# Self-attention projections as three products of high and low parts

**Trace summary.** The page is one execution under the profiler, slowest core; times in us unless marked ns, Lnnn a source line. Parts: engine busy times, 40 slices in busy tenths (PEclk is TensorE's granted clock), DMA queues, the critical chain, the costliest instruction groups (busy, mean ns, idle before and its releaser), DMA issues. The chain is left out here.

```text
span 3160.1 us, 47605 instructions
## 1 busy us (share of the span) xinstructions
PE 2821.2 (89%) x15658; PEld 1970.7 (62%) x15658; DVE 1567.6 (50%) x2755; ACT 1248.5 (40%) x2778; POOL 1109.1 (35%) x1023
## 2 busy tenths in 40 slices
PE   7987989995699698799989979999998889999997
PEld 3553444434587345488868857777777736777762
DVE  3475437755211237578754348888884350111115
ACT  2462425562111146456642246666663202222220
POOL 2352235661110225255534434444442012222216
PEclk9899999997799789999999989999999889999998
DMA  2332433301797333256656643344331109999986
GB/s 90 74 88 97 157 95 73 80 12 32 249 323 246 107 73 89 74 200 226 235 203 210 202 180 154 146 165 166 148 150 70 49 1 333 348 342 349 343 275 208
DMA packets 320540, 526.47 MB, mean 167 GB/s; under 512 B 35778, under 2 KB 169282, under 8 KB 312228
## 3 DMA queue, kind: packets, MB, share of 16 engines
q1 hardware_dynamic: 292004, 453.61, 43.8%
q0 software_dynamic: 13440, 44.05, 4.5%
q10 hardware_dynamic: 14976, 27.27, 2.4%
HBM read 369.52 MB, written 130.02 MB: 158 GB/s over the span
## 5 line engine op out<-in xcount | busy, mean ns | idle before, releaser
L1741 PE MATMUL ps<-moe_blocks_xgt,moe_blocks_w 128*128 128x128 f32 (+1 forms) x3072 | 363.0, 277 | 7.3 <-DMA moe_blocks_b1s<-rb_cols 4.3
L2639 POOL TENSOR_TENSOR normed<-normed,xa_core_rinv 128x257 f32<-128x257 f32 (+1 forms) x256 | 260.7, 1041 | 283.5 <-DVE xa_core_rinv L2572 283.5
L1741 PEld LDWEIGHTS ps<-moe_blocks_xgt,moe_blocks_w 128*128 128x128 f32 (+1 forms) x3072 | 349.9, 184 | 12.2 <-issue 10.6
L1812 DVE COPY moe_blocks_y<-ps 128x512 f32<-128x512 f32 x104 | 71.9, 692 | 456.1 <-PE ps L1723 456.1
L1723 PE MATMUL ps<-moe_blocks_w,moe_blocks_ht 128*128 128x512 f32 (+1 forms) x624 | 284.9, 593 | 0.0
L2619 ACT ACTIVATE normed<-normed,xa_core_nmax,xa_rq 128x257 f32<-128x257 f32 (+1 forms) x256 | 206.4, 808 | 186.7 <-DVE xa_core_nmax L2581 186.7
L550 POOL TENSOR_TENSOR sa_w<-sa_w,sa_core_rinv 128x256 f32<-128x256 f32 (+3 forms) x128 | 159.3, 1254 | 237.1 <-DVE sa_core_rinv L497 237.1
L1689 POOL COPY moe_blocks_idx<-moe_index 128x1 uint32 (+1 forms) x104 | 19.2, 184 | 563.6 <-PE ps L1714 437.6
L2264 POOL TENSOR_TENSOR normed<-normed 128x512 f32<-128x512 f32 x96 | 150.4, 1567 | 129.1 <-DVE normed L2217 129.1
L1762 ACT ACTIVATE moe_blocks_xgt<-ps 128x512 f32<-128x512 f32 x104 | 62.1, 597 | 304.1 <-PE ps L1714 304.1
L787 DVE TENSOR_REDUCE xa_nmax<-ps 128x1 f32<-128x1024 f32 x128 | 149.1, 1216 | 55.7 <-PE ps L778 55.7
(11 more groups left out here) (330 smaller groups left out, 6520.8 us busy)
## 6 DMA issues: line engine op xcount, KB each, us to landing
moe_blocks_w<-L_ffn_rw SPq DMA_DIRECT2D x80, 704.0 KB
moe_blocks_w<-L_ffn_rw SPq DMA_DIRECT2D x80, 512.0 KB
moe_blocks_w<-L_ffn_w SPq DMA_DIRECT2D x24, 1408.0 KB
k_parts<-xa_kq_parts SPq DMA_DIRECT2D x64, 512.0 KB, 3.0
v_parts<-xa_v_parts SPq DMA_DIRECT2D x128, 256.0 KB, 2.7
xa_core_k<-k_parts SPq DMA_DIRECT2D x32, 1024.0 KB
xa_core_v<-v_parts SPq DMA_DIRECT2D x32, 1024.0 KB
moe_y<-moe_blocks_y ACTq DMA_DIRECT2D x104, 256.0 KB
```

Source lines behind the costliest of these rows:

```text
L1741: mm = nc.tensor.matmul(g.ps[0:fn, 2 + s % 2 + 2 * half, f * P:(f + 1) * P], w1s[s][:, k, half * F + f0:half * F + f0 + fn], xgt[:, s % 2, ...
L2639: ins = nc.gpsimd.tensor_tensor(prob[:, n % PR, lo:hi], prob[:, n % PR, lo:hi], rinv[:, n % PR, m:m + 1].to_broadcast([P, hi - lo]), ALU.mult)
```

**Old kernel.**

| what | before |
|---|---|
| median of three runs | 3166.28 us |
| profiled execution, its own time | 3161.87 us |
| its span in the trace | 3160.1 us |
| busy: PE, DVE, ACT, POOL | 2821.2, 1567.6, 1248.5, 1109.1 us |
| granted TensorE clock, mean | 0.942 |
| layer 0: norm stage, then q and k, then v | 14.1 to 22.3, to 91.2, to 118.8 us |
| layer 1: norm stage, then q and k, then v | 56.4, 64.1, 119.1 us after 1000 us; v ends at 1146.7 us |

**Task.**

```python
def layernorm(x, eps=1e-5):
    return (x - mean(x)) / sqrt(var(x) + eps)

def self_attention(x, Wq, Wk, Wv, Wo):        # x: (2, 512, 512), W: (512, 512)
    q, k, v = x @ Wq.T, x @ Wk.T, x @ Wv.T    # 16 heads of 32
    q, k = rope(q), rope(k)                   # layer 0 only
    s = where(causal, q @ k.T / sqrt(32), -inf)
    return (softmax(s) @ v) @ Wo.T

x = x + self_attention(layernorm(x), ...)
```

**Change tried.** The norm stage writes no float32 `normed` any more. ScalarE copies each turned tile to `x_high` in float32r (a rounded form), and VectorE subtracts that from PSUM into `x_low`, also float32r. In the projection stage ScalarE and VectorE split the weights in the same way, in twelve groups of 128 columns (four of q, four of k, four of v): the four of q at the start, and each later one when the unit that last used its place is done. Each float32 product becomes three float32r products. The swap products stay float32. The rotation's buffers now lie in `normed`, and the second head pack gets its place, and its transfers, at the start of the attention stage.

```diff
@@ layer_norm
+            def low(dve, t):
+                dve.wait_ge(high_done, t + 1)
+                cols = slice(t * P, (t + 1) * P)
+                nc.vector.tensor_tensor(parts[1][:, :, cols], g.ps[:, t % 4, :].rearrange("p (k c) -> p k c", k=KC),
+                                        parts[0][:, :, cols], ALU.subtract).then_inc(copied, 1)
...
                 for t in range(NT):
                     nc.vector.tensor_scalar(xn[:, t, :], g.x[:, t, :], g.mv[:, t, 0:1], g.rstd[:, t:t + 1],
                                             ALU.subtract, ALU.mult).then_inc(normed, 1)
+                    if parts is not None and t >= 2:
+                        low(dve, t - 2)
+                for t in range(NT - 2, NT if parts is not None else 0):
+                    low(dve, t)
...
-                    nc.scalar.activation(g.xt[:, :, t * P:(t + 1) * P],
+                    out = g.xt if parts is None else parts[0]
+                    nc.scalar.activation(out[:, :, t * P:(t + 1) * P],
                                          g.ps[:, t % 4, :].rearrange("p (k c) -> p k c", k=KC),
-                                         ACT.Copy).then_inc(copied, 1)
+                                         ACT.Copy).then_inc(copied if parts is None else high_done, 1)
@@ HeadPacks
-        self.packed = [st.sbuf(f"packed{n}", [self.ROWS, HPC, 2, S], F32R) for n in range(2)]
+        self.packed = []
+        self.grow(st)
...
+    def grow(self, st):
+        n = len(self.packed)
+        self.packed.append(st.sbuf(f"packed{n}", [self.ROWS, HPC, 2, S], F32R))
@@ project_self
+    def high_columns(act, q):
+        part, c = divmod(q, KC)
+        if c == 0:
+            act.wait_ge(w_loaded[part], 16)
+        nc.scalar.activation(w_high[:, :, c * P:(c + 1) * P], w[:, :, q * P:(q + 1) * P], ACT.Copy).then_inc(w_highs, 1)
+
+    def low_columns(dve, q):
+        c = q % KC
+        dve.wait_ge(w_highs, q + 1)
+        nc.vector.tensor_tensor(w_low[:, :, c * P:(c + 1) * P], w[:, :, q * P:(q + 1) * P],
+                                w_high[:, :, c * P:(c + 1) * P], ALU.subtract).then_inc(w_lows, 1)
...
             heads.pack(sp, 0)
-            heads.pack(sp, 1)
...
-                if j % 8 == 0:
-                    pe.wait_ge(w_loaded[part], 16)
+                if b == 0:
+                    pe.wait_ge(w_lows, j // B + 1)
...
                 for k in range(KC):
-                    mm = nc.tensor.matmul(g.ps[:, j % 4, :], w[:, k, part * D + c * P:part * D + (c + 1) * P],
-                                          g.xt[:, k, b * S:(b + 1) * S], start=(k == 0), stop=(k == KC - 1))
+                    mm = split_matmul(nc, g.ps[:, j % 4, :], w_high[:, k, cols], w_low[:, k, cols], x_high[:, k, rows],
+                                      x_low[:, k, rows], start=(k == 0), stop=(k == KC - 1))
...
-            pe.wait_ge(w_loaded[2], 16)
+            pe.wait_ge(w_lows, 3 * KC)
...
-                    mm = nc.tensor.matmul(g.ps[:, 6 + t % 2, :], g.xt[:, k, t * P:(t + 1) * P], w[:, k, 2 * D:3 * D],
-                                          start=(k == 0), stop=(k == KC - 1))
+                    mm = split_matmul(nc, g.ps[:, 6 + t % 2, :], x_high[:, k, rows], x_low[:, k, rows], w_high[:, k, :],
+                                      w_low[:, k, :], start=(k == 0), stop=(k == KC - 1))
...
@@ project_self, ScalarE
+            for q in range(KC):
+                high_columns(act, q)
             for j, (c, b, dst, part) in enumerate(units):
                 act.wait_ge(made, j + 1)
...
+                if b == B - 1:
+                    high_columns(act, KC + j // B)
...
@@ project_self, VectorE
+            for q in range(KC):
+                low_columns(dve, q)
+            for j, (c, b, dst, part) in enumerate(units):
+                if b == B - 1:
+                    low_columns(dve, KC + j // B)
...
@@ self_core
+    heads.grow(st)
...
-            for i in range(2, NI):
-                sp.wait_ge(scores, U * (i - 1))
+            for i in range(1, NI):
+                if i >= 2:
+                    sp.wait_ge(scores, U * (i - 1))
                 heads.pack(sp, i)
```

More of the change, by code:

```diff
@@ L136, in _, with layer_norm @@
                     rn.root(nc, act, t)
-def layer_norm(nc, g, name, turn=True, rows_dram=None, prefetch=None):
+def layer_norm(nc, g, name, turn=True, rows_dram=None, prefetch=None, parts=None):
     with Stage(nc, name) as st:
@@ L144, in layer_norm @@
         normed, turned, copied = st.sem("normed"), st.sem("turned"), st.sem("copied")
+        high_done = st.sem("high_done") if parts is not None else None
         rows_stored = st.sem("rows_stored")
@@ L207, in load_weights @@
                              ).then_inc(w_loaded[part], 16)
-        layer_norm(nc, g, name + "_ln", prefetch=load_weights)
         with Stage(nc, name + "_proj") as pr:
-            project_self(nc, g, pr, w, w_loaded, rope, qk, v, wos, wo, wo_loaded, masks, mask, heads)
+            x_high, x_low = pr.sbuf("x_high", [P, KC, T], F32R), pr.sbuf("x_low", [P, KC, T], F32R)
+            layer_norm(nc, g, name + "_ln", prefetch=load_weights, parts=(x_high, x_low))
+            project_self(nc, g, pr, x_high, x_low, w, w_loaded, rope, qk, v, wos, wo, wo_loaded, masks, mask, heads)
         with Stage(nc, name + "_core") as co:
@@ L279, in wait_packed, with project_self @@
         eng.wait_ge(self.packed_in[i % 2], 16 * self.DMAS * (i // 2 + 1))
-def project_self(nc, g, st, w, w_loaded, rope, qk, v, wos, wo, wo_loaded, masks, mask, heads):
+def project_self(nc, g, st, x_high, x_low, w, w_loaded, rope, qk, v, wos, wo, wo_loaded, masks, mask, heads):
     made, copied = st.sem("made"), st.sem("copied")
@@ L289, in project_self @@
         cos, sin, swap = st.sbuf("cos", [P, S]), st.sbuf("sin", [P, S]), st.sbuf("swap", [P, P])
-        raw, rc, rs = st.sbuf("raw", [P, RAW, S]), st.sbuf("rc", [P, 2, S]), st.sbuf("rs", [P, 2, S])
+        free = g.xt[:, :, :].rearrange("p k (a n) -> p (k a) n", n=S)
+        raw, rc, rs = free[:, 0:RAW, :], free[:, RAW:RAW + 2, :], free[:, RAW + 2:RAW + 4, :]
         swapped, cos_done, sin_done, rotated = (st.sem("swapped"), st.sem("cos_done"), st.sem("sin_done"),
@@ L293, in project_self @@
     r_loaded = st.sem("r_loaded")
+    w_high, w_low = st.sbuf("w_high", [P, KC, D], F32R), st.sbuf("w_low", [P, KC, D], F32R)
+    w_highs, w_lows = st.sem("w_highs"), st.sem("w_lows")
+    def high_columns(act, q):
[8 more added lines that the diff above has]
+                                w_high[:, :, c * P:(c + 1) * P], ALU.subtract).then_inc(w_lows, 1)
     with nc.Block() as block:
@@ L318, in _ @@
             for j, (c, b, dst, part) in enumerate(units):
-                if j % 8 == 0:
-                    pe.wait_ge(w_loaded[part], 16)
+                if b == 0:
+                    pe.wait_ge(w_lows, j // B + 1)
                 if j >= 4:
                     pe.wait_ge(copied, j - 3)
+                cols, rows = slice(c * P, (c + 1) * P), slice(b * S, (b + 1) * S)
                 for k in range(KC):
-                    mm = nc.tensor.matmul(g.ps[:, j % 4, :], w[:, k, part * D + c * P:part * D + (c + 1) * P],
-                                          g.xt[:, k, b * S:(b + 1) * S], start=(k == 0), stop=(k == KC - 1))
+                    mm = split_matmul(nc, g.ps[:, j % 4, :], w_high[:, k, cols], w_low[:, k, cols], x_high[:, k, rows],
+                                      x_low[:, k, rows], start=(k == 0), stop=(k == KC - 1))
                 mm.then_inc(made, 1)
@@ L334, in _ @@
                     pe.wait_ge(v_copied, t - 1)
+                rows = slice(t * P, (t + 1) * P)
                 for k in range(KC):
-                    mm = nc.tensor.matmul(g.ps[:, 6 + t % 2, :], g.xt[:, k, t * P:(t + 1) * P], w[:, k, 2 * D:3 * D],
-                                          start=(k == 0), stop=(k == KC - 1))
+                    mm = split_matmul(nc, g.ps[:, 6 + t % 2, :], x_high[:, k, rows], x_low[:, k, rows], w_high[:, k, :],
+                                      w_low[:, k, :], start=(k == 0), stop=(k == KC - 1))
                 mm.then_inc(v_made, 1)
@@ L373, in _ @@
         def _(dve):
[L374 to L383, removed]
+            for q in range(KC):
[3 more added lines that the diff above has]
+                    low_columns(dve, KC + j // B)
+                if rope:
+                    if j == 0:
+                        dve.wait_ge(r_loaded, 48)
+                    dve.wait_ge(swapped, j + 1)
+                    nc.vector.tensor_tensor(rs[:, j % 2, :], g.ps[:, 4 + j % 2, :], sin[:, :],
+                                            ALU.mult).then_inc(sin_done, 1)
+                    dve.wait_ge(sin_done, j + 1)
+                    dve.wait_ge(cos_done, j + 1)
+                    nc.vector.tensor_tensor(dst[:, b * KC + c, :], rc[:, j % 2, :], rs[:, j % 2, :],
+                                            ALU.add).then_inc(rotated, 1)
             heads.low(nc, dve, 0)
```

**Forecast.** TensorE was taken to bound both projection stages. Cheaper products gain 31.4 us; less 5.6 (norm stages), 3.2 (first split weights) and 3.1 us (ahead of v), that is 19.5 us gained, so 3146.8 us, range 3140 to 3154 us.

**Effect.** The kernel needs nearly the same time, 0.33% less.

The changed kernel takes 3155.66 us (median of six runs, 3152.06 to 3157.70) against 3165.47 us of six runs before: 9.8 us less, a ratio of 0.9967 with a 95% interval of 0.9955 to 0.998. The interval lies clear of 1: the kernel is faster, as forecast, but by half of the forecast 19.5 us, and its time lies 1.7 us above the range.

The account below looks back on a forecast made before the run.

Parts of the forecast that it names:

- a product got cheaper: q, k and v projections: each product falls from 0.86 to 0.70 us, 31.4 us gained over both layers.
- The norm stages: Norm stage of each layer: VectorE's eight added subtractions make it some 2.8 us longer per layer.
- the first split weights: Start of the projections: TensorE waits 1.6 us for the first column group's copy and subtraction, with the handovers.
- ahead of v: Before v: its last column group is split only after k's last unit is copied; waits of 1.2 and 1.9 us.
- The first step that failed: the clock: Projections: TensorE's full clock right after the norm stage was taken to speak against a half clock; no cost in the sum.
- the strongest way to the other side: Waits leave one layer's 288 new products at half clock: 0.232 us more each, 67 us, 3214 us; chance of slower 0.04.
- The second step that failed: that the gain reaches the end: Whole kernel: the 19.5 us gained in the norm and projection stages was taken in full off the kernel's time.

**Why the prediction was right in kind and wrong in size.**

**The main cause of the gain.** TensorE's row of products sets the end of both projection stages (busy for 60.87 of 63.60 us in layer 0's q and k after, and for 45.97 of 49.30 us in layer 1's), and a product got cheaper: two float32 matmuls of 0.43 us, 0.86 us, became three float32r matmuls of 0.227 us, 0.68 us. That was forecast as 0.70 us. Over 192 products in both layers it is worth about 34 us.

**The waits that were forecast.** The norm stages, where VectorE now makes the low parts too, grew by 2.35 and 2.91 us (forecast 2.8 each); between the barrier and the first product lie 1.4 us for the first split weights (forecast 1.6); ahead of v TensorE waits 1.4 and 1.9 us for its split weights (forecast 1.2 and 1.9). These steps hold.

**The first step that failed: the clock.** The prediction named a half clock as the strongest way to the other side, priced it for a whole layer, 67 us, and put it aside because the clock was full behind the norm stage of the kernel before. But that kernel left TensorE idle for 1.45 us ahead of the first product, and the changed one for 3.5 us, with gaps of up to 0.40 us between the tiles turned before it (timeline of TensorE in layer 0, before and then after; the idle time stands at the end):

```profile
22.33 7.10 PE L324 MATMUL ps<-normed,sa_w 128*128 128x512 f32 x16 [1.45 <-PEq L67]
```

```profile
21.78 0.66 PE L196 MATMUL ps<-identity,sa_ln_xn 128*128 128x128 f32 x4 [0.40 <-DVE sa_ln_xn L173]
25.92 0.79 PE L2061 MATMUL ps<-sa_proj_x_high,sa_proj_w_high 128*128 128x512 f32 x1 [3.48 <-DVE sa_proj_w_low L325]
```

What a half clock costs split products stands in the trace of before. In layer 1's cross-attention, behind a wait of 4.48 us, they start 0.43 us apart from the second on, at a granted clock of 0.50 (1638.00 to 1641.10 us), and then 0.23 us apart, at 1.00:

```profile
1638.00 0.79 PE L2015 MATMUL ps<-xa_v_w_high,xa_made_ctx_high 128*128 128x512 f32 x1 [4.48 <-DVE xa_v_w_low L2409]
1638.60 0.63 PE L2016 MATMUL ps<-xa_v_w_low,xa_made_ctx_high 128*128 128x512 f32 x1
1639.02 0.63 PE L2017 MATMUL ps<-xa_v_w_high,xa_made_ctx_low 128*128 128x512 f32 x1
...
1641.59 0.40 PE L2015 MATMUL ps<-xa_v_w_high,xa_made_ctx_high 128*128 128x512 f32 x1
1641.82 0.39 PE L2016 MATMUL ps<-xa_v_w_low,xa_made_ctx_high 128*128 128x512 f32 x1
```

That is 0.2 us more each, not the prediction's 0.232, so by estimate some 58 us for 288 of them and not 67; and no run shows a half clock as long as a layer's new products: in all the traces the stretches at 0.50 last 3.4 to 54.6 us.

In the trace of after the granted clock was at 0.50 for 6.8 us in each layer: 12 and 10 products came 0.43 instead of 0.23 us apart, and after the 1.9 us wait ahead of layer 1's v eight more did. At 0.2 us each that is 6.0 us. Not every wait did this, nor for as long: behind the 1.4 us ahead of layer 0's v the clock stayed full, and in two of the other traces with the change in layer 0 it was at half for 3.4 us, with a projection stage of 86.1 instead of 87.1 us. Filling the idle time with products nobody reads kept the clock at 1.00, shortened the two projection stages by 6.3 us and the kernel to 3147.77 us, 7.9 us less by the ratios, whose intervals touch: the stages' 6.3 us is the surer figure. The right price lay between nothing and a layer. TensorE waited here for VectorE, and the float32r matmuls came 0.43 us apart behind the 3.5 us wait and 0.23 us apart with the wait filled.

So the self-attention stages (norm, projections, attention) gained 16.8 us and not 19.5: the clock took 6.0 us, which cheaper products (34 for 31.4 us) and shorter attention stages (1.7 us in sum) partly made up; these terms leave about 1 us unexplained. Of the attention stages only layer 1's counts, 137.7 to 137.9 us in three traces with the change and 139.3 and 139.5 us in two without; layer 0's scatters from 137.8 to 139.7 us over the traces of both kernels.

**The second step that failed: that the gain reaches the end.** The sum took the stages behind for unchanged. With layer 0 changed alone the stages gained 9.3 us and the kernel 4.4 us by the ratio (interval 1.6 to 7.6); with layer 1 alone 8.7 and 7.6 us. The kernels cut off behind layer 0's cross-attention differ by 4.1 us, those cut behind its experts by 4.9 us, each good to about 3 us, where the self-attention alone gained 8.7. The change puts 197 more records of TensorE ahead of layer 0's cross-attention, and the program code comes in packets of 16384 bytes, on average one in 250 records of TensorE in the cut kernel before (26 packets) and one in 248 in the cut changed one (27). So a packet that arrived 47 to 49 us into the cross-attention's projection stage now arrived at 53 to 54.5 us, among the stores of q. A store landed late, ScalarE and VectorE followed, and TensorE waited 3.0 to 3.9 us instead of 1.5 us; in three of four such traces the clock then fell to half for 6.8 us and the stage took 159.6 to 161.4 us instead of 155.5. In the fourth, that of the whole changed kernel, the clock stayed full, and the stage took 155.76 us in spite of its 3.0 us wait: there the wait alone cost the stage next to nothing. In the core stage TensorE waited 0.6 to 1.7 us for a transfer next to another moved packet; with the old layer 0 it waited 0.6 us in three of four traces, some 35 us earlier, next to that packet's old place. Moving the packets back with 15 products nobody reads, early in the cut changed kernel, brought TensorE's wait to 1.6 us and the projection stage to 155.26 us, and gave 5.1 us of time. That kernel is 0.0031 below the cut kernel before, 9.8 us with intervals of some 2.5 us: the whole gain of the stages arrives. Moving the packets late in the cut kernel before, with 49 such products, brought the wait to 2.9 us and the stage to 159.56 us.

**What stays open.** 16.8 less some 4 to 5 us is about 12 us, inside the interval of the measured ratio (6.3 to 14.2 us); whether later stages take a further 2 us can't be told. The cross-attention's core took 269.8 us in the trace of before and 272.7 in that of after, but three others with the old layer 0 show 271.7 to 272.9, so that difference can't be put down to the change. TensorE's waits are much alike in the two; what differs is the half clock with which the stage starts, a granted clock of 0.50 for the first 12.3 us before and for the first 22.2 us after. What decides how long it lasts was not tried, nor how a code packet holds a store up.

**What to carry to other kernels.**

Where a change makes TensorE's products cheaper but makes it wait first, price the first products behind each new wait at the half clock if the old kernel's wait was shorter (here 3.5 us instead of 1.45 us, then 6.8 us of matmuls 0.43 instead of 0.23 us apart), and see whether independent work can fill it. A gain read from one stage is only the kernel's gain if the stages behind it stay as they were; the 197 more records of TensorE here brought the code packet of an unchanged stage from 47 to 49 us to 53 to 54.5 us behind its start, so compare stage by stage and, where an unchanged stage moves, look at which transfer landed late. Two single traces are not enough for that: a stage is only called slower when several traces on either side agree.

**What was not expected of the hardware.**

- One 16 KB packet of program code among the stores of an unchanged stage cost TensorE 1.5 to 2.4 us more of waiting, and with the clock's fall 4 to 6 us of the stage; without the fall, in one trace, the stage lost 0.2 us.
- The same wait need not have the same end. Layer 1's routing is unchanged code; TensorE waits 1.24 us in the trace of before and 1.25 us in that of after, and the six matmuls behind the next two take 2.84 us there, at a granted clock of 1.00, and 4.54 us here, where the clock is at 0.50 for 3.4 us:

```profile
2553.48 1.09 PE L1345 MATMUL ps<-moe_loads_b,moe_route_gt 33*128 33x512 f32 x2 [1.24 <-ACT moe_route_gt L1409]
2554.51 2.84 PE L1347 MATMUL ps<-moe_loads_sw,moe_route_ht 128*128 128x512 f32 x6
```

```profile
2541.61 1.09 PE L1391 MATMUL ps<-moe_loads_b,moe_route_gt 33*128 33x512 f32 x2 [1.25 <-ACT moe_route_gt L1455]
2542.63 4.54 PE L1393 MATMUL ps<-moe_loads_sw,moe_route_ht 128*128 128x512 f32 x6
```
